# Rows of an expert tile turned before the previous tile's first layer, and the first weights issued and split before the barrier

## The diff under test

Four parts. In TensorE's step the turning of tile t goes from behind the first layer of tile t-1 to in front of it, and in ScalarE's step the cast of the rows of tile t goes from behind the gelus of tile t-1 to in front of them. The weights of tiles 0 and 1 are issued by ScalarE as soon as the tiles are known. The weights of tile 0 are split before the barrier, by ScalarE and VectorE at the end of the routing; the two tensors that this needs are allocated earlier. SyncE issues only the rows of tile 0 before the barrier; those of tile 1 go out in the first steps of the loop.

```diff
 def on_sync(sp):
         fill(sp, range(0, EXPERTS, 2))
+        sp.wait_ge(did, TILES_KNOWN)
+        row = sp.value_load(k.tile_row[0:1, 0:1], min_val=0, max_val=SLOTS - TT)
         sp.wait_ge(filled, 16 * EXPERTS)
-        sp.wait_ge(did, TILES_KNOWN)
-        e = [sp.value_load(k.tile_expert[0:1, t:t + 1], min_val=0, max_val=EXPERTS - 1) for t in range(2)]
-        load_weights(sp, e[0], 0)
         sp.wait_ge(k.scattered, 16 * SEQS)
-        for t in range(2):
-            row = sp.value_load(k.tile_row[0:1, t:t + 1], min_val=0, max_val=SLOTS - TT)
-            k.load_rows(sp, row, t)
-        load_weights(sp, e[1], 1)
+        k.load_rows(sp, row, 0)

     def on_scalar(act):
         fill(act, range(1, EXPERTS, 2))
+        act.wait_ge(did, TILES_KNOWN)
+        for t in range(2):
+            e = act.value_load(k.tile_expert[0:1, t:t + 1], min_val=0, max_val=EXPERTS - 1)
+            load_weights(act, e, t)
         act.wait_ge(did, SHIFTED)
         act.activation(ex, low, ACT.Exp).then_inc(exp_done, 1)
+        act.wait_ge(k.raw_dma[0], 48)
+        k.cast_weights(act, 0)
...
         then(dve.reciprocal(k.pmax, total))
+        dve.wait_ge(k.w_high, 3)
+        k.subtract_weights(dve, 0)
...
+    def cast_weights(act, r):
+        act.copy(k.we_split[:, r, 0, :], k.raw[:, r, 0, 0:F0]).then_inc(k.w_high, 1)
+        act.copy(k.we_split[:, r, 1, :], k.raw[:, r, 1, 0:F0]).then_inc(k.w_high, 1)
+        act.copy(k.b1_now[:, r, :], k.raw[:, r, 0, F0:F0 + FC]).then_inc(k.w_high, 1)
+
+    def subtract_weights(dve, r):
+        dve.tensor_tensor(k.we_split[:, r, 2, :], k.raw[:, r, 0, 0:F0], k.we_split[:, r, 0, :], ALU.subtract
+                          ).then_inc(k.w_low, 1)
+        dve.tensor_tensor(k.we_split[DB:P, r, 1, :], k.raw[DB:P, r, 1, 0:F0], k.we_split[DB:P, r, 1, :], ALU.subtract
+                          ).then_inc(k.w_low, 1)
...
@@ SyncE in the loop
                     k.load_weights(sp, e, j)
+                if live(t, 0, TILES, 1):
                     row = sp.value_load(k.tile_row[0:1, bass.ds(t, 1)], min_val=0, max_val=SLOTS - TT)
                     wait(sp, t_in, t - 1)
                     k.load_rows(sp, row, j)
...
@@ TensorE in the loop
             for t, j, b in steps(pe, TILES, 2, 2, HEAD):
+                if live(t, 0, TILES):
+                    pe.wait_ge(x_dma[j], 32 * (b + 1))
+                    wait(pe, x_low, t)
+                    ...
+                    mm.then_inc(t_in, 1)
                 if live(t, 1, TILES):
                     s, r = t - 1, (j - 1) % 2
                     pe.wait_ge(w_low, 2 * s + 2)
...
-                if live(t, 0, TILES):
-                    pe.wait_ge(x_dma[j], 32 * (b + 1))
-                    wait(pe, x_low, t)
-                    ...
-                    mm.then_inc(t_in, 1)
                 if live(t, 2, TILES):
...
@@ ScalarE in the loop
-                if live(t, 0, TILES):
+                if live(t, 0, TILES, 1):
                     act.wait_ge(raw_dma[j], 48 * (b + 1))
                     wait(act, u_in, BANKS * (t - 1))
-                    act.copy(ws[:, j, 0, :], raw[:, j, 0, 0:F0]).then_inc(w_high, 1)
-                    act.copy(ws[:, j, 1, :], raw[:, j, 1, 0:F0]).then_inc(w_high, 1)
                     wait(act, gelued, BANKS * (t - 1))
-                    act.copy(b1[:, j, :], raw[:, j, 0, F0:F0 + FC]).then_inc(w_high, 1)
+                    k.cast_weights(act, j)
+                if live(t, 0, TILES):
+                    act.wait_ge(t_in, t + 1)
+                    wait(act, u_in, BANKS * (t - 1))
+                    act.copy(xt[:, j, AH:BH + 1, :], bank[3][:, :].rearrange("p (i n) -> p i n", i=2)).then_inc(x_high, 1)
                 if live(t, 1, TILES):
                     ...
-                if live(t, 0, TILES):
-                    act.wait_ge(t_in, t + 1)
-                    act.copy(xt[:, j, AH:BH + 1, :], bank[3][:, :].rearrange("p (i n) -> p i n", i=2)).then_inc(x_high, 1)
...
@@ VectorE in the loop
+                if live(t, 0, TILES, 1):
+                    dve.wait_ge(w_high, 3 * t + 3)
+                    k.subtract_weights(dve, j)
                 if live(t, 0, TILES):
-                    dve.wait_ge(w_high, 3 * t + 3)
-                    (the two subtractions of the weights)
                     dve.wait_ge(x_high, t + 1)
```

More of the change, by code:

```diff
@@ L127, in tower @@
         k.bank = [ctx.enter_context(nc.psum_tensor(f"bank{i}", [P, 512], F32)) for i in range(8)]
-        keep = region("keep", 10316 + TILES + EXPERTS - SEQS * RD + SEQS * EXPERTS)
+        keep = region("keep", 10332 + TILES + EXPERTS - SEQS * RD + SEQS * EXPERTS)
         k.HL = keep.take(SEQS, DL)
@@ L167, in tower @@
             k.wide = Region(left.enter_context(nc.sbuf_tensor("wide", [P, WIDE], F32)), WIDE)
+            k.we_split = left.enter_context(nc.sbuf_tensor("expert_w1_split", [P, 2, 3, F0], F32R))
+            k.x_split = left.enter_context(nc.sbuf_tensor("expert_rows_split", [P, 2, 4, TT], F32R))
             with ExitStack() as right:
@@ L180, in tower @@
             k.wz_low = both.enter_context(nc.sbuf_tensor("wz_low", [P, WZ], F32R, side="right"))
-            k.we_split = left.enter_context(nc.sbuf_tensor("expert_w1_split", [P, 2, 3, F0], F32R))
-            k.x_split = left.enter_context(nc.sbuf_tensor("expert_rows_split", [P, 2, 4, TT], F32R))
             experts(nc, k, A)
@@ L623, in load_weights @@
             eng.dma_start(k.raw[DB * half:DB * (half + 1), r, 1, 0:F0], A["w1b_e"][:, e, :]).then_inc(k.raw_dma[r], 16)
+    k.w_high, k.w_low = sem("c_w_high"), sem("c_w_low")
+    def cast_weights(act, r):
[7 more added lines that the diff above has]
+                          ).then_inc(k.w_low, 1)
     k.load_rows, k.load_weights = load_rows, load_weights
+    k.cast_weights, k.subtract_weights = cast_weights, subtract_weights
     route_sync, route_scalar, route_vector = routing(k, load_weights)
@@ L881, in experts @@
     t_in, x_high, x_low, u_in, gelued = (sem("c_" + n) for n in ("t_in", "x_high", "x_low", "u_in", "gelued"))
-    w_high, w_low, o_in, y_ready = (sem("c_" + n) for n in ("w_high", "w_low", "o_in", "y_ready"))
+    o_in, y_ready = sem("c_o_in"), sem("c_y_ready")
+    w_high, w_low = k.w_high, k.w_low
     AH, BH, AL, BL = range(4)
@@ L915, in _ @@
             for t, j, b in steps(pe, TILES, 2, 2, HEAD):
+                if live(t, 0, TILES):
+                    pe.wait_ge(x_dma[j], 32 * (b + 1))
+                    wait(pe, x_low, t)
+                    for i in range(2):
+                        for a in range(2):
+                            mm = pe.transpose(bank[3][:, TT * i + P * a:TT * i + P * (a + 1)],
+                                              xr[:, j, a, P * i:P * (i + 1)], k.ident)
+                    mm.then_inc(t_in, 1)
                 if live(t, 1, TILES):
@@ L990, in _ @@
             for t, j, b in steps(dve, TILES, 2, 2, HEAD):
+                if live(t, 0, TILES, 1):
+                    dve.wait_ge(w_high, 3 * t + 3)
+                    k.subtract_weights(dve, j)
                 if live(t, 0, TILES):
-                    dve.wait_ge(w_high, 3 * t + 3)
-                    dve.tensor_tensor(ws[:, j, 2, :], raw[:, j, 0, 0:F0], ws[:, j, 0, :], ALU.subtract).then_inc(w_low, 1)
-                    dve.tensor_tensor(ws[DB:P, j, 1, :], raw[DB:P, j, 1, 0:F0], ws[DB:P, j, 1, :], ALU.subtract
-                                      ).then_inc(w_low, 1)
                     dve.wait_ge(x_high, t + 1)
```

## The program it belongs to

```python
xt = x.reshape(-1, d)                       # 4096 tokens, d = 192
logits = xt @ Ws + bs                       # 8 experts
routes = jnp.argmax(probs, axis=-1)
h = jax.nn.gelu(jnp.einsum('td,edf->etf', xt, W1) + b1[:, None, :], approximate=False)   # f = 768
y = jnp.einsum('etf,efd->etd', h, W2) + b2[:, None, :]
out = jnp.take_along_axis(y, routes[None, :, None], axis=0)[0] * prob_max[:, None]
```

## Baseline

| what | before |
|---|---|
| median of 3 runs (lowest to highest) | 1062.59 us (1059.52 to 1062.74) |
| the profiled execution: its time, its span | 1060.69 us, 1058.9 us |
| TensorE, matmuls: busy | 975.1 us (92%) |
| TensorE, weight loads: busy | 886.7 us (84%) |
| VectorE, ScalarE, GpSimd: busy | 680.1, 628.0, 202.7 us |
| mean granted clock of TensorE | 0.965 |

### Profiler output for the unedited kernel

How to read it: one execution, slowest core, us unless ns; L and a number is a source line. 1 busy time by engine, 2 the same in 40 slices (tenths; PEclk the granted TensorE clock), 3 DMA queues, 4 the chain that set the end, 5 groups by cost and what they waited for, 6 DMA issues and landing times. The chain is left out here.

```text
span 1058.9 us, 23577 instructions
## 1 busy us (share of the span) xinstructions
PE 975.1 (92%) x7262; PEld 886.7 (84%) x7263; DVE 680.1 (64%) x1753; ACT 628.0 (59%) x2139; POOL 202.7 (19%) x403
## 2 busy tenths in 40 slices
PE   7989999259999995999999999999999999679998
PEld 6879988159999994888798989898989898559997
DVE  3825666523554432676887777878877777577765
ACT  2524444245665651676777777777777777575552
POOL 6512556600000002335111111111111110200000
PEclk9989999679999997999999999999999999889999
DMA  7642000376755531111000000000000000000001
GB/s 190 168 184 80 20 27 28 122 199 194 212 161 162 151 103 38 30 32 46 2 2 0 0 0 0 0 0 0 0 0 0 0 1 1 1 1 31 30 24 38
DMA packets 45469, 60.25 MB, mean 57 GB/s; under 512 B 12288, under 2 KB 36314, under 8 KB 44890
## 3 DMA queue, kind: packets, MB, share of 16 engines
q1 hardware_dynamic: 35754, 43.64, 14.0%
q0 software_dynamic: 4608, 9.44, 3.2%
q10 hardware_dynamic: 5040, 6.33, 1.7%
HBM read 43.71 MB, written 12.58 MB: 53 GB/s over the span
## 5 line engine op out<-in xcount | busy, mean ns | idle before, releaser
L1238 ACT ACTIVATE wz_a<-bank,attend_free 128x128 f32<-128x128 f32 x512 | 181.4, 367 | 115.9 <-DVE attend_free L1362 114.3
L1362 DVE TENSOR_REDUCE attend_free<-bank 128x4 f32<-128x512 f32 x128 | 88.0, 689 | 51.9 <-PE bank L1156 46.7
L1166 PE MATMUL bank<-tokens_turned,wz_high_and_b 128*128 128x256 f32 x384 | 109.2, 284 | 0.9 <-DVE tokens_turned L1401 0.9
L1169 PE MATMUL bank<-tokens_turned,wz_high_and_b 128*128 128x256 f32 x384 | 108.9, 284 | 0.0
L1167 PE MATMUL bank<-tokens_turned,wz_high_and_b 128*128 128x256 f32 x384 | 108.9, 284 | 0.0
L1168 PE MATMUL bank<-tokens_turned,wz_low 128*128 128x256 f32 x384 | 108.9, 284 | 0.0
L1170 PE MATMUL bank<-tokens_turned,wz_high_and_b 128*128 128x256 f32 x384 | 108.7, 283 | 0.0
L1238 ACT ACTIVATION_READ_ACCUMULATOR wz_a<-bank,attend_free 128x1 f32 x512 | 104.2, 204 | 0.0
L947 PE MATMUL bank<-wide,turned 128*128 x552 | 93.3, 326 | 0.0
L947 PEld LDWEIGHTS bank<-wide,turned 128*128 128x128 f32 x552 | 89.2, 190 | 0.0
L1122 POOL TENSOR_TENSOR attend_free<-attend_free,keep 128x1 f32<-128x1 f32 x64 | 12.6, 197 | 387.1 <-DVE attend_free L1295 387.1
(11 more groups left out here) (319 smaller groups left out, 2880.5 us busy)
## 6 DMA issues: line engine op xcount, KB each, us to landing
wide<-in_w1a_e SPq DMA_DIRECT2D x23, 387.0 KB, 3.5
wide<-in_w1b_e SPq DMA_DIRECT2D x46, 192.0 KB, 3.9
wide<-in_w_e SPq DMA_DIRECT2D x4, 1152.0 KB, 11.5
turned<-sorted_x SPq DMA_DIRECT2D x23, 192.0 KB, 3.2
sorted_y<-turned ACTq DMA_DIRECT2D x23, 192.0 KB, 3.2
out<-forward_free SPq DMA_DIRECT2D x32, 96.0 KB, 1.6
keep<-rows SPq DMA_DIRECT2D x16, 189.0 KB
wz_a<-in_wz SPq DMA_DIRECT2D x8, 204.0 KB, 3.5
```

Source lines behind the costliest of these rows:

```text
L1166: pe.matmul(o, wz[:, 0, m], src[:, AH, :], start=True, stop=False)
L1169: pe.matmul(o, wz[:, 1, m], src[:, BH, :], start=False, stop=False)
L1238: ins = act.activation(probs[:, par, a, :], bank[i][:, S * p:S * (p + 1)], ACT.Exp, bias=neg[:, par, a:a + 1], accum_out=sums[:, par, a:a ...
L1362: dve.tensor_reduce(neg[:, par, HP * odd:HP * (odd + 1)], bank[odd][:, :].rearrange("p (a b) -> p a b", a=HP), X, ALU.max, negate=True).th ...
```

## Forecast, written ahead of the run

The prediction took TensorE as full in the steady loop, leaving only the entry, paid once: first layer 1.5 us earlier plus one turning of about 1.0 us, 2.5 us gained, giving 1059.8 us, range 1056.5 to 1062.5.

## Timing with the edit

Change in run time: -0.88%.

The changed kernel takes 1051.23 us (median of 4 runs, 1050.47 to 1052.95) against 1062.21 us before (4 runs): a ratio of 0.9912, 95% interval 0.9884 to 0.994. The profiled execution took 1050.47 us with a span of 1048.6 us, 10.3 us less than the 1058.9 us before. That is four times the 2.5 us forecast and outside the range. In 57 runs of the kernel before that were made beside the experiments its medians were 1059.43 to 1060.1 us, so the gain is rather 8 to 9 us than the 11 us of these two medians.

What follows compares the result with a forecast made beforehand.

Steps and rivals of the forecast that it cites:

- The steady loop has nothing to gain: Expert tiles' steady loop: TensorE is full, first layers 7.93 us apart without idling, so the new order gains nothing there.
- The rival of the prediction: Steady loop: turning first meets late rows, 21 steps stall 0.3 us each, 6.3 us lost, about 1066.4 us; slower: chance 0.07.
- The barrier and the first layer of tile 0: Entry to expert tiles: barrier at 215.3, tile 1's rows land near 219.9, first layer starts at 220.9, 1.5 us earlier.
- What follows the first layer: Entry, after tile 0's first layer starts: one turning, about 1.0 us, is already done, making 2.5 us gained in all.
- All later work is packed behind it, so the end moves by that much.: Everything after the entry: shifts earlier by the entry's 2.5 us, so the kernel's end moves by the same amount.

## Looking back

### Why the prediction was wrong

The forecast was 2.5 us of gain, about 1059.8 us; 11 us were measured, about 9 by the recorded ratio of 0.9912. There are two causes of about the same size, and they were taken apart, each against 1060.1 us for the kernel before: with 64 bytes of unused memory added to it and nothing else the kernel took 1055.24 us, ratio 0.9951 (0.9932 to 0.997); with the whole change but those 64 bytes it took 1057.04 us, ratio 0.9958 (0.9937 to 0.9979).

- **The steady loop has nothing to gain.** Right. TensorE was full there at 7.93 us per tile, and is at 7.93 us now. The rival of the prediction, a stall of 0.3 us per step that would have led to 1066.4 us, did not come: the turnings of the loop show no idle time.
- **The barrier and the first layer of tile 0.** Right in the end, by two errors that cancelled. The prediction had VectorE's last subtraction ahead of the barrier end near 214.6 us, the rows of tile 1 land 5.3 us behind that and the first layer start at 220.9. The subtraction ended at 215.94, 1.3 us late; tile 1 was turned 4.4 us behind it, at 220.30, and the first layer started at 221.06.
- **What follows the first layer.** Too small: the second layer of tile 0 came 4.55 us earlier, not 2.5; counted from the last scatter of the routing, which takes out the shift of whole profiles, about 4.2 us. The prediction counted the start of the first layer and one turning. It left out that, before, the rows of tile 1 were turned only behind that layer, with no second layer yet to cover their cast and subtraction: TensorE stood idle for 1.74 us, in the row that the profile calls "issue". With the new order alone this wait is gone and the second layer of tile 0 starts 1.5 to 1.9 us earlier. Another 0.83 us of the 4.55 are TensorE's clock, which rose from half to full 2.7 us into the first layer instead of 4.6. They are chance as far as the traces show: in six profiles of kernels whose entry was not changed this layer took 4.8 to 5.9 us from its first to its last start, and in the changed kernel 4.8. This step alone would not have put the time outside the range: the change without the 64 bytes took 1057.04 us, inside the forecast's 1056.5 to 1062.5.
- **"All later work is packed behind it, so the end moves by that much."** This is the step that failed. The work behind the experts did not merely start earlier: the attention stage took 5.8 us less, a term that the prediction put at nothing, and for a reason that was in the diff and in no row read for it: a region of SBUF grew by 16 words. `tokens_turned`, the moving operand of 1,920 matmuls of the attention stage (384 of each of five lines), came to lie 64 bytes nearer to their weights. At a full granted clock these matmuls started 0.1199 us apart and then 0.1174: 1,920 times 0.0025 us is 4.8 us. With the weights, and the scratch memory allocated behind them, moved 64 bytes towards it and `tokens_turned` in its old place the distance of starts was 0.1174 us as well, and the ratio 0.9948 (0.993 to 0.9965). So it is not a place of the moving operand by itself that counts, but how the tensors on the two sides of SBUF lie to each other. The remaining 1.0 us of the stage fits its entry: its matmuls ran at the half clock for 3.4 us instead of 5.5, and 2.1 us at half pace cost about 1.05 us. When the clock rises there differs from profile to profile (3.4 to 5.9 us in ten of them), so I do not count that as a gain of the change.

Two stages whose matmul operands all moved together did not change. The first layers of the expert tiles kept their mean distance of starts in the loop, 0.1196 us before and after. The first-layer matmuls of the feed-forward stage run from 930.4 to 1038.6 before and from 920.2 to 1028.4 after, 108.2 us both, but that is a weak check: kernels with these tensors at the old place had 106.9 to 109.8 us.

What stays open is the rule, and which tensors it joins. That it is the two operands of these matmuls is the nearest reading, not one that was shown: together with the weights the scratch memory behind them was moved, which other engines use meanwhile, and the change moved everything behind the grown region. Moving `z` and `attend_free` alone, which the same stage writes and reads, by 64 bytes did nothing (0.1198 us), but with `tokens_turned` 64 bytes and `z` 128 bytes further on the distance of starts was 0.1183, although both operands lay where the change has them; and 128 bytes for all gave 0.1182. So the distance of the two operands alone does not set the pace. No run told what in the memory makes the difference.

### What to carry to other kernels

Read every line of a diff for what it moves in memory: a size that nothing uses moves all that is allocated behind it, and here that was worth as much as all the rest of the change (ratios 0.9951 and 0.9958). When a stage that no edit touches changes its time, compare the distance of consecutive matmul starts in it before looking for waits, and try the shift by itself, since it costs one line. Compare starts in two profiles from an event that both have, here the last scatter: with the entry unchanged they differed by up to 4 us. At the head of a pipeline count each stage's chain separately: a chain that is covered in the steady state lies bare for the second tile as well as for the first.

### What the runs showed of the hardware

Matmuls of 128x256 elements (fp32r operands, each behind its own weight load) at the full granted clock start 0.1174 to 0.1199 us apart, depending on where the tensors that they and the other engines use lie in SBUF; equal places gave equal distances, to 0.0001 us, in four kernels (0.1199) and again in two (0.1174). Moving the weights and the scratch memory behind them by 64 bytes, with all else in place, changed 0.1199 to 0.1174 us.

The Trainium skill, page "TensorE: Matmul & The Clock Gate", section "Step-by-step: what each phase is for", says that TensorE has two independent read ports, so that loading the next weights takes no read bandwidth from the running matmul. The page says nothing of places; independent ports alone would give the place of the weights no reason to matter, and in this case it mattered. Whether the weight load and the moving operand get in each other's way, or another access does, no run here shows.
